# Attention 0: the sums of the probabilities on VectorE, four pairs and the sum so far by one reduction over rows

## What was changed

VectorE no longer adds each pair to a running sum in `acc`. It waits for a group of four pairs and sums these four rows of `probs` and the sum so far, which is now a row of `probs` too, by a tensor_reduce over rows (of a view with the rows innermost), in three parts of the columns (SUM_PARTS = 3), at three of the next four pairs. `probs` gets two more rows for that, row 0 and row 5; the eight slots are rows 1 to 4 and 6 to 9. The count `acc_v` goes up by four with the third part. GpSimd keeps its pairwise sums, in one buffer of `acc` instead of two in turn, and its join at a chunk's end writes into the same row of `probs` as VectorE's last sum. The fold is a tensor_reduce over that row's two halves, three pairs later than before; the denominators, reciprocals and the scaling of the output come two or three pairs later too.

```diff
-FOLD_AT, DENOMINATOR_AT, KEEP_AT, RECIPROCAL_AT, OUT_AT, FINISH_AT = 4, (7, 4), (11, 8), (8, 5), (11, 9), 17
-SPREAD_AT, BIAS_AT, MAXIMA_AT = (10, 7), (13, 12), 30
+FOLD_AT, DENOMINATOR_AT, KEEP_AT, RECIPROCAL_AT, OUT_AT, FINISH_AT = 7, (9, 4), (13, 8), (10, 5), (13, 9), 19
+SPREAD_AT, BIAS_AT, MAXIMA_AT = (12, 7), (15, 12), 30
...
+SUM_PARTS = 3
...
+def row_of(n):
+    r = n % SLOTS
+    return r + r // GP + 1
+
+def sum_row(group):
+    return (group + 1) % 2 * (GP + 1)
+
+def tile_row(g):
+    return HV * row_of(g // HV) + g % HV
...
-        probs = sb("probs", [P, SLOTS, 2 * QC])
-        acc = sb("acc", [P, 2, 2 * QC])
+        probs = sb("probs", [P, SLOTS + 2, 2 * QC])
+        acc = sb("acc", [P, max(GCOLS, 2 * CW)])
...
# GpSimd
-                sums = acc_odd[:, cols_here] if p % 2 else acc[:, cg % 2, cols_here]
+                sums = acc_odd[:, cols_here] if p % 2 else acc[:, cols_here]
                 pool.wait_ge(tile_probs, HV * (n + 1))
-                if p == 2:
-                    wait(pool, dsum_ready, cg)
-                elif p == 3:
+                if p < 4:
                     wait(pool, acc_joined, cg)
                 else:
                     pool.wait_ge(acc_g, SLOTS + n - 1)
...
             def join_sums(cg):
                 cols_here = slice(0, gpsimd_columns(cg))
                 pool.wait_ge(acc_g, SLOTS + (cg + 1) * PAIRS)
-                pool.tensor_tensor(acc[:, cg % 2, cols_here], acc[:, cg % 2, cols_here], acc_odd[:, cols_here],
+                wait(pool, dsum_ready, cg)
+                pool.tensor_tensor(probs[:, sum_row((cg + 1) * NG - 1), cols_here], acc[:, cols_here], acc_odd[:, cols_here],
                                    ALU.add).then_inc(acc_joined, 1)
...
# VectorE
-            def add_sums(cg, p):
-                if p == 0:
-                    return
-                n, cols_here = cg * PAIRS + p, slice(gpsimd_columns(cg), 2 * QC)
-                dve.wait_ge(tile_probs, HV * (n + 1))
-                if p == 1:
-                    wait(dve, dsum_ready, cg)
-                else:
-                    dve.wait_ge(acc_v, SLOTS + n)
-                so_far = probs[:, (n - 1) % SLOTS, cols_here] if p == 1 else acc[:, cg % 2, cols_here]
-                dve.tensor_tensor(acc[:, cg % 2, cols_here], so_far, probs[:, n % SLOTS, cols_here],
-                                  ALU.add).then_inc(acc_v, 2 if p == 1 else 1)
+            def add_group(cg, j, part):
+                group, lo = cg * NG + j, gpsimd_columns(cg)
+                n = 2 * QC - lo
+                cols_here = slice(lo + part * n // SUM_PARTS, lo + (part + 1) * n // SUM_PARTS)
+                if part == 0:
+                    dve.wait_ge(tile_probs, HV * GP * (group + 1))
+                    dve.wait_ge(acc_v, SLOTS + GP * group)
+                    if j == 1:
+                        dve.wait_ge(dsum_ready, cg + 1)
+                first = group % 2 * (GP + 1)
+                rows = slice(first + (j == 0), first + 1 + GP)
+                ins = dve.tensor_reduce(probs[:, sum_row(group), cols_here], probs[:, rows, cols_here].rearrange("p s c -> p c s"),
+                                        AX.X, ALU.add)
+                if part == SUM_PARTS - 1:
+                    ins.then_inc(acc_v, GP)
...
-                    dve.tensor_tensor(dsum[:, :], acc[:, cg % 2, 0:QC], acc[:, cg % 2, QC:2 * QC], ALU.add).then_inc(dsum_ready, 1)
+                    dve.tensor_reduce(dsum[:, :], probs[:, sum_row((cg + 1) * NG - 1), :].rearrange("p (t q) -> p q t", t=HV), AX.X,
+                                      ALU.add).then_inc(dsum_ready, 1)
...
                 def chunk(cg, first, last):
                     for p in range(PAIRS):
                         maxima(cg, p)
-                        if p > 0:
-                            add_sums(cg, p - 1)
-                        elif not first:
-                            add_sums(cg - 1, PAIRS - 1)
+                        if p == FOLD_AT and not first:
+                            fold_sums(cg - 1)
+                        j, part = divmod(p, GP)
+                        if part < SUM_PARTS and j > 0:
+                            add_group(cg, j - 1, part)
+                        elif part < SUM_PARTS and not first:
+                            add_group(cg - 1, NG - 1, part)
```

More of the change, by code:

```diff
@@ L439, in conv_seq @@
         pre = obuf[:, 0:CW]
-        y1 = [acc[:, i, 0:CW] for i in range(2)]
+        y1 = [acc[:, i * CW:(i + 1) * CW] for i in range(2)]
         a3 = 0
@@ L627, in add_sums @@
                     pool.wait_ge(acc_g, SLOTS + n - 1)
-                pool.tensor_tensor(sums, probs[:, (n - 2) % SLOTS, cols_here] if p < 4 else sums, probs[:, n % SLOTS, cols_here],
+                pool.tensor_tensor(sums, probs[:, row_of(n - 2), cols_here] if p < 4 else sums, probs[:, row_of(n), cols_here],
                                    ALU.add).then_inc(acc_g, 3 if p == 3 else 1)
@@ L783, in exponentials @@
                     act.wait_ge(acc_g, g // HV + 1)
-                act.activation(tprobs[:, g % TSLOTS, :], ps[:, SBANKS[g % len(SBANKS)], :], ACT.Exp).then_inc(tile_probs, 1)
+                act.activation(tprobs[:, tile_row(g), :], ps[:, SBANKS[g % len(SBANKS)], :], ACT.Exp).then_inc(tile_probs, 1)
             def pad_rows(lo, hi, outputs):
@@ L1142, in values @@
                         mm = pe.matmul(ps[side(half), SUMS[r], 0:QC // 2], VX[side(r), i, :],
-                                       tprobs[side(r), g % TSLOTS, at(half * QC // 2, QC // 2)], start=i == 0, stop=i == TILES - 1)
+                                       tprobs[side(r), tile_row(g), at(half * QC // 2, QC // 2)], start=i == 0, stop=i == TILES - 1)
                         if i == TILES - 1:
@@ L1635, in chunk @@
                         maxima(cg, p)
-                        if p > 0:
-                            add_sums(cg, p - 1)
-                        elif not first:
-                            add_sums(cg - 1, PAIRS - 1)
+                        if p == FOLD_AT and not first:
[5 more added lines that the diff above has]
+                            add_group(cg - 1, NG - 1, part)
                         if not first:
-                            if p == FOLD_AT:
-                                fold_sums(cg - 1)
                             if p == RECIPROCAL_AT[0]:
@@ L1675, in attend0 @@
                 cg = LCH - 1
-                add_sums(cg, PAIRS - 1)
+                for part in range(SUM_PARTS):
+                    add_group(cg, NG - 1, part)
                 fold_sums(cg)
```

## The computation

```python
def layer0(x):
    b, c, h, w = x.shape
    n = h * w                                             # 9216
    g_x     = conv1x1(x, g_w, g_b).reshape(b, c, n).transpose(0, 2, 1)
    theta_x = conv1x1(x, theta_w, theta_b).reshape(b, c, n).transpose(0, 2, 1)
    phi_x   = conv1x1(x, phi_w, phi_b).reshape(b, c, n)
    f = jnp.einsum('bnc,bcm->bnm', theta_x, phi_x)
    attn = softmax(f, axis=-1)                            # needs the sum of exp over m
    y = jnp.einsum('bnm,bmc->bnc', attn, g_x)
    y = y.transpose(0, 2, 1).reshape(b, c, h, w)
    w_y = conv1x1(y, w_w, w_b)
    return (w_y - bn_mean) * bn_gamma * rsqrt(bn_var + EPS) + bn_beta + x
```

## The kernel as it stood

| | |
|---|---|
| median of 3 runs | 2554.13 us (2532.65 to 2607.09) |
| the profiled execution's own time | 2534.66 us |
| its span, slowest of 8 cores | 2532.8 us (2526.6 to 2532.8) |
| granted TensorE clock, mean | 0.964 to 0.966 |
| PE busy | 2348.4 us (93%) |
| DVE busy | 2194.7 us (87%) |
| ACT busy | 1854.6 us (73%) |
| POOL busy | 1251.6 us (49%) |

### Profiler output for the unedited kernel

One profiled execution on the slowest core, in us unless ns is written; L12 is line 12 of the kernel. 1 busy time (PEld: TensorE's weight loads), 2 busy tenths in 40 slices (PEclk: granted clock), 3 DMA queues, 4 the chain that ended last, 5 costly groups with the idle time before them and its releaser, 6 DMA issues. The chain is left out here.

```text
span 2532.8 us, 89334 instructions; the slowest of 8 cores (2526.6 to 2532.8 us)
## 1 busy us (share of the span) xinstructions
PE 2348.4 (93%) x38823; PEld 1554.1 (61%) x38823; DVE 2194.7 (87%) x3705; ACT 1854.6 (73%) x3423; POOL 1251.6 (49%) x830
## 2 busy tenths in 40 slices
PE   5899999999999999999986877999999999999997
PEld 2566556555655555566764534766677666776686
DVE  6898999899898989998997968999999999999952
ACT  5677778777777777887762336887788877888784
POOL 4578899888888888998884720000000000000000
PEclk7899999999999999999997977999999999999997
DMA  3000000000000000000000000000000000000000
GB/s 97 2 2 3 2 3 3 3 2 3 2 3 3 2 3 2 3 3 2 3 3 1 1 0 1 3 2 3 2 2 2 3 2 2 3 3 2 2 2 11
DMA packets 2201, 12.45 MB, mean 5 GB/s; under 512 B 400, under 2 KB 912, under 8 KB 1680
## 3 DMA queue, kind: packets, MB, share of 16 engines
q1 hardware_dynamic: 1520, 5.26, 0.8%
q10 hardware_dynamic: 288, 1.47, 0.2%
HBM read 3.83 MB, written 0.59 MB: 2 GB/s over the span
## 5 line engine op out<-in xcount | busy, mean ns | idle before, releaser
L1142 PE MATMUL ps<-probs,arena 64*64 64x256 f32 x20736 | 1890.2, 377 | 2.8 <-ACT obuf L765 2.8
L784 ACT ACTIVATE probs<-ps 128x512 f32<-128x512 f32 x2592 | 1476.2, 599 | 322.6 <-PE ps L1183 169.0
L1142 PEld LDWEIGHTS ps<-probs,arena 64*64 64x64 f32 x20736 | 1089.3, 133 | 287.7 <-issue 18.9
L1591 DVE TENSOR_REDUCE mxp<-ps 128x1 f32<-128x512 f32 x1632 | 1054.4, 684 | 86.5 <-PE ps L1123 82.6
L1123 PE MATMUL ps<-arena,QA 64*64 64x512 f16 x5032 | 943.8, 375 | 66.8 <-DVE tmp L1534 20.1
L1183 PE MATMUL ps<-QA,arena 64*64 64x512 f16 x5184 | 792.4, 379 | 0.6 <-ACT probs L784 0.4
L1567 DVE TENSOR_TENSOR acc<-acc,probs 128x432 f32<-128x432 f32 (+1 forms) x612 | 588.9, 962 | 3.3
L628 POOL TENSOR_TENSOR acc_odd<-acc_odd,probs 128x592 f32<-128x592 f32 (+1 forms) x288 | 492.6, 1710 | 88.9 <-ACT probs L784 88.6
L628 POOL TENSOR_TENSOR acc<-acc,probs 128x592 f32<-128x592 f32 (+1 forms) x288 | 493.3, 1713 | 37.6 <-ACT probs L784 31.7
L1252 PE MATMUL ps<-QA,arena 64*64 64x512 f16 x2592 | 499.4, 378 | 1.4 <-ACT QA L881 1.3
L1183 PE MATMUL ps<-QB,arena 64*64 64x512 f16 x2592 | 494.6, 377 | 0.0
(11 more groups left out here) (192 smaller groups left out, 1278.4 us busy)
## 6 DMA issues: line engine op xcount, KB each, us to landing
X<-image SPq DMA_DIRECT2D x3, 768.0 KB, 13.2
KX<-arena SPq DMA_DIRECT2D x4, 384.0 KB, 4.3
par<-params ACTq DMA_DIRECT2D x1, 1200.5 KB, 14.2
out_dram<-arena SPq DMA_DIRECT2D x4, 144.0 KB, 1.9
KX<-arena SPq DMA_DIRECT2D x1, 352.0 KB, 3.5
KX<-arena SPq DMA_DIRECT2D x1, 320.0 KB, 6.0
par<-params ACTq DMA_DIRECT2D x1, 235.5 KB, 7.6
arena<-X SPq DMA_DIRECT2D x2, 24.0 KB, 1.8
```

The costliest lines, as they stand in the source:

```text
L784: act.activation(tprobs[:, g % TSLOTS, :], ps[:, SBANKS[g % len(SBANKS)], :], ACT.Exp).then_inc(tile_probs, 1)
L1142: mm = pe.matmul(ps[side(half), SUMS[r], 0:QC // 2], VX[side(r), i, :], tprobs[side(r), g % TSLOTS, at(half * QC // 2, QC // 2)], start=i ...
L1591: dve.tensor_reduce(mxp[:, cg % 2, qt, at(HV * kc + e, 1)], bank_of("max", cg, v, e), AX.X, ALU.max).then_inc(max_taken[b], 1)
```

## Forecast, written ahead of the run

TensorE was taken as the nearest limit, partly waiting for VectorE: 36 to 45 us recoverable, less 5 to 10 for late slots, about 33 us from 2533 to 2554. Forecast 2510 us, range 2475 to 2570.

## Measured

Run time went up by 3.4%.

The changed kernel is slower. Against the kernel before, its ratio is 1.034 (95% interval 1.022 to 1.047): it took 2634.5 to 2634.8 us, where the kernel before took 2532.7 to 2555.5 in this comparison and 2530.6 to 2534.0 nearly every time in the later ones at full clock. In what follows the loss is counted as 102 us, 2634.5 less 2532.4. The changed kernel itself was timed in this comparison alone, so differences from it are between comparisons; in all of them the kernel before is most often within 2 us of 2532.4. The medians over all executions are 2676.6 and 2554.8 us; they hold some in which TensorE was granted less of its clock, and the comparisons leave those out.

What follows compares the result with a forecast made beforehand.

Steps and rivals of the forecast that it cites:

- Where TensorE stood: Attention 0, 800 to 1200 us: TensorE is the nearest limit, busy 389.6 of 400 us, VectorE just behind at 361.7.
- the price of a reduction over rows: VectorE's new sums: 720 elements take about 0.8 to 0.95 us, 2.4 to 2.85 us a group, against about 3.6 before.
- its way to be slower: Reading rows 4 KB apart at half rate: 4.8 us a group, 60 us more, near 2610 us; chance of slower 0.15.
- the release of the slots: Slots freed with a group's third part, about one pair before ScalarE needs them, instead of seven pairs' slack: 5 to 10 us charged.
- The step about contention: VectorE's running sum takes 909 ns on average, 1.25 us beside busy GpSimd, so the two seem to disturb each other.
- The gain that was to be had: Attention 0: 2 to 2.5 us a chunk recoverable from removed VectorE work, 36 to 45 us over 18 chunks.

## Afterwards

### Why the prediction was wrong

The forecast was 2510 us, a gain of about 33 us, from a lighter VectorE. The kernel took 2634.5 us, a ratio of 1.034 (1.022 to 1.047).

**The main cause.** The change made VectorE's work in attention 0 dearer, and it gave back the slots of the exponentials late; both together cost 102 us (2634.5 less 2532.4, the kernel before at full clock). A reduction of 5 x 144 elements takes 1431 ns, 4.29 us for a group of four pairs, where the four pairwise sums took 3.64. Over the whole of attention 0 VectorE's sums and folds took 715.4 us, where they had taken 634.4. With 80 of VectorE's 432 columns moved to GpSimd, so that a group costs VectorE 3.59 us, the changed kernel took 2552 us: 82 of 102 us were gone. With 12 slots instead of 8 and the same dear reductions it took 2590 us: 44 were gone. With both it took 2533 us, a ratio of 1.0003 (0.9992 to 1.0014). The two shares overlap (82 + 44 is more than 102): the late release cost 44 us with the dear reductions and 20 with the cheaper ones, though ScalarE idled 112 us in 1000 for them in both, in 55 waits of 2.0 us and in 100 of 1.1. That the busier VectorE can't catch up between the waits would explain it; no run tests that apart. The later fold has a small share: put alone into the kernel before, it cost about 4 us.

**Where TensorE stood: right, and it makes the rest worse.** The prediction read TensorE as the nearest limit with VectorE just behind it. The changed kernel shows how near VectorE was: TensorE's busy time fell from 97% to 92% at full clock, while VectorE stayed at 90% and got through 8% less of the program.

**The step that failed: the price of a reduction over rows.** The prediction took the rate of the maximum over 512 elements, 677 ns, and made 0.8 to 0.95 us of it for 720 elements. Those elements lie side by side; the new ones lie in different rows. The trace of the changed kernel has the price of both kinds (L1588 are the new sums, L1654 the fold, L1572 and L1527 reductions over elements side by side):

```profile
L1588 DVE TENSOR_REDUCE probs<-probs 128x144 f32<-128x720 f32 x408 | 583.5, 1431 | 2.5 <-ACT probs L804 2.4
...
L1588 DVE TENSOR_REDUCE probs<-probs 128x144 f32<-128x576 f32 x51 | 60.3, 1182 | 0.0
L1588 DVE TENSOR_REDUCE probs<-probs 128x198 f32<-128x990 f32 x24 | 44.8, 1901 | 1.8 <-ACT probs L804 1.1
...
L1527 DVE TENSOR_REDUCE mxf<-ps 128x1 f32<-128x1024 f32 x36 | 43.8, 1218 | 3.2 <-DVEq L1532 1.8 <-PE ps L1126 1.4
...
L1654 DVE TENSOR_REDUCE dsum<-probs 128x512 f32<-128x1024 f32 x18 | 22.2, 1235 | 0.0
...
L1572 DVE TENSOR_REDUCE scratch<-X 128x1 f32<-128x512 f32 x9 | 6.1, 682 | 0.1
```

From 576 to 720 elements the time grows by 249 ns, from 720 to 990 by 470: 1.73 and 1.74 ns an element, and about 0.18 us fixed. The first step adds elements at the same 144 results, so it is the elements read that cost, not the results. Side by side, 512 elements take 682 ns (a sum, read from SBUF) and 1024 take 1218 (a maximum, read from PSUM): 1.05 ns an element and 0.15 us fixed. The Trainium skill ("VectorE: DVE Perf Modes", section "Specifications") gives VectorE a clock of 0.96 GHz; at one element a cycle that makes an estimate of 1.04 ns an element, and the trace agrees for elements side by side. So the new form paid 1.5 to 1.8 times the price that it was given, and the saving of 0.8 to 1.2 us a group became a cost of 0.65 us. The prediction named dear reads of rows 4 KB apart as its way to be slower, at 1.6 us a part, 4.8 us a group and 2610 us, but gave it a chance of 0.15; the real price was 1.43 us, and the time still came out 24 us above that estimate.

**The step that was too small: the release of the slots.** Its place was seen (the third part of a group ends about one pair before ScalarE needs the slot, where there had been seven pairs of slack), but 5 to 10 us were charged. It cost 44 us at the real price of a part. Even with parts of 1.20 us it cost 20. The charge had no row behind it, and one pair of room isn't enough where VectorE is behind: in the trace it works without a gap, two maxima (1.30 us) and a part (1.42 us) still stand ahead of the release, and ScalarE idles 2.94 us. The kernel before with its slots told free four at a time took 2682 us, but its pairwise sums grew from 909 to 1099 ns with it, so it shows that the late count hurts and not how much by itself.

**The step about contention: right, but a small thing.** The prediction took the pairwise sums and GpSimd's to disturb each other. (It read GpSimd as busy throughout from 740.4 to 761.0 us; in the first third it is busy for 6.72 of 6.88 us, which changes nothing.) Pairwise sums read two operands in SBUF, and GpSimd's sum over 592 columns took 1.74 us before and takes 1.45 us now. The Trainium skill ("SBUF — State Buffer", section "SBUF: two separate sides") says that VectorE with two SBUF inputs and GpSimd take a shared pair of ports in turn, each for a whole instruction; the trace agrees, with 1.45 us beside reductions of one input and 1.74 beside sums of two. GpSimd's busy time fell from 888 to 693 us in 1000. About 120 of the 195 us are the lower price (an estimate: 424 sums at 0.29 us less each); the rest is that it got through 8% less of the program. GpSimd wasn't the limit, so this gained nothing by itself. With 672 columns for GpSimd the room is used: its sums take 1.62 us.

**The gain that was to be had: not shown.** The prediction took 36 to 45 us as recoverable from a lighter VectorE. That is more than its own row bears: 26.8 us in 1000 of idling before the maxima's matmuls come to about 34 us in the 1250 us of attention 0. No run shows the gain: with 12 slots and 3.59 us a group VectorE has as much work as before (895.6 us in 1000, against 903.7), and the time is the same. What 2.4 to 2.85 us a group would bring was not tried.

### What to carry to other kernels

Take the price of a reduction from a row with the same walk through memory, or measure it: four or five rows innermost, 4096 bytes apart, cost 1.74 ns an element here, side by side about 1.05. When small steps are merged into one larger, look at what the small ones released. Here the merged form held back four slots, and four more slots took the waits away; without them the lateness was paid on the engine that waits, and it was dearer with the busier VectorE. And where two causes are suspected, take away each and then both; here each alone would have been given more than its share.

### What the runs showed of the hardware

The jump between rows isn't dear as such. The fold reads pairs of elements that lie 2048 bytes apart and takes 1235 ns for 1024, where 1024 side by side take 1218; four or five rows 4096 bytes apart take 1.74 ns an element, and 4160 bytes apart they took 1409 instead of 1431 ns a part. Whether the number of rows or the distance beyond 2048 bytes makes the difference stays open. The Trainium skill ("SBUF — State Buffer", section "Door 1: The DMA port swizzle") says that consecutive accesses to one 16-byte line run at full bandwidth and that each access to a new line pays; the group sums agree with it and the fold doesn't, and the measurement decides.

A comparison of VectorE's work has to be read at the same clock of TensorE. With a granted clock of 0.86 from 600 to 1200 us a 64x512 matmul took 417 ns instead of 378, and in the changed kernel with 12 slots VectorE was busy for 523.5 of these 600 us, where it was busy for 560.5 at full clock. That kernel is 2.1% slower than the kernel before at full clock; at the low clock it took 2699.0 us against 2690.6. The mean clocks of the two weren't quite the same there (0.89 to 0.93 against 0.89 to 0.91 in most executions), so the 0.3% isn't a measured loss, but it shows how a slower TensorE can hide a VectorE that is too busy.
